# Masked graph attention with residual and layer norm: order of the SyncE queue, row length of the moved tile, and one weight product in two halves

## The chip, the cores and the metric

The kernel runs on one core of a Trainium2 chip. The metric is the device time of the program in microseconds. The profiled execution has a time of its own beside its span (first to last instruction).

## The reference

There are 32 graphs (B = 32) of 512 nodes (L) with 512 features (D), all in float32. The adjacency is an integer mask.

```
scale = 1 / sqrt(512)
Q, K, V = x @ Wq, x @ Wk, x @ Wv
sc  = where(adj == 0, -inf, (Q @ K^T) * scale)     # a row that is masked throughout: 0
out = softmax(sc) @ V
y   = x + out @ Wo + bo
result = (y - mean(y)) * rsqrt(var(y) + 1e-5) * gamma + beta
```

## The kernel before, in words

**Products and parts.** Two products of weights are made once: `m_qk` from Wq and Wk, and `m_vo` from Wv and Wo. For each graph there are then four products of 512 x 512 x 512 on TensorE: queries (`m_qk` and the transposed x), scores (queries and x), values (x and `m_vo`, so that Wo is already in them) and attend (probabilities and values). Each operand is held as a high and a low part, and a product is the sum of high-high, high-low and low-high. So a product is 4 output tiles of 128 rows, each with 4 steps over the contraction and 3 matmuls a step: 48 matmuls of 128 x 128 by 128 x 512. Every matmul loads its own weights. `near` and `far` are the two sets of four PSUM banks.

**Order on TensorE.** Ahead of the loop stand the two weight products (lines 262 to 273 of the profile's file), the queries and values of graph 0. A graph then has scores(b), queries(b+1), attend(b), values(b+1). The last two graphs are written out: scores(30), queries(31), attend(30), scores(31), values(31), attend(31). Attend waits at each of its four output tiles i for `pt_lo`, the low part of row block i of the transposed probabilities.

**The transposed probabilities.** ScalarE makes the exponentials, VectorE transposes them in blocks of 32 x 32 into `blocks` (line 432), and SyncE then moves 16 pieces of 32 partitions by 513 floats from `blocks` to `p_t[1]`, the low tile of the pair `p_t` (line 162). The 513th float of each row carries the row sum. ScalarE copies row i to the high tile (line 298, the same line for all such copies), and VectorE subtracts to get the low part in place (line 390). Both `blocks` and the low tile have four rows of `RUN_ROOM` floats in each partition; the tile `p_t` and what stands ahead of it in the order of allocation is all that TensorE reads. In the prologue the four weights borrow other tiles for their parts: Wv^T sits in `p_t`, Wo in `q_t`.

**Output.** When attend has made tile i, VectorE adds the residual (line 449) and takes moments. Ahead of the first of them it takes the reciprocals of all four row sums (line 441), so it needs all pieces. ScalarE normalises (line 316), GpSimd multiplies by gamma and adds beta (lines 560 and 563), and `out_ready` then counts. The last graph goes through a shorter chain, tile by tile, with four stores of its own (line 216).

**The SyncE queue.** It issues all transfers in program order, each after its waits. For graph b it has, in this order: the next x rows (line 166), the transposed x two graphs on (line 153), the store of the former graph's output, `store(b - 1)` (lines 169 to 172, it waits for `out_ready`), the 16 pieces of graph b (it waits for `blocks_ready`), and the next adjacency (line 156). The last graph has no loads. The adjacency becomes an additive mask on VectorE (line 399) before the next scores are masked.

Of the kernel before, what the change touches and what calls it, by code (L numbers as in the profile page):

```python
# [25 lines left out]
Q = 32  # L26
QUADS = P // Q
RUN = 512 + 1
RUN_ROOM = 512 + 32


def graph_attention(nc, xT, x, adj, wqT, wkT, wvT, wo, bo, gamma, beta, out):
    B, L, D = x.shape
    C = D // P
# [8 lines left out]
    with ExitStack() as ctx:  # L43
# [3 lines left out]
        def sem(name):  # L47
            return ctx.enter_context(nc.semaphore(name))
# [46 lines left out]
        w_hi = sem("w_hi")  # L95
        w_lo = sem("w_lo")
        m_ps = sem("m_ps")
        m_hi = sem("m_hi")
        m_lo = sem("m_lo")
        xt_hi = sem("xt_hi")  # L100
# [38 lines left out]
        w_part = [v, x_t[1], p_t, q_t]  # L139
# [10 lines left out]
        @block.sync  # L150
        def _(sp):
            def load_xt(b):
                sp.dma_start(x_t_raw[:], xT[b]).then_inc(xt_loaded, 16)

            def load_adj(b):
                sp.dma_start(adj_raw[:], adj[b]).then_inc(adj_loaded, 16)

            def move_blocks(b):
                sp.wait_ge(blocks_ready, STEPS * b + STEPS)
                for a in range(QUADS):  # L160
                    for q in range(QUADS):
                        sp.dma_start(p_t[1][Q * q:Q * q + Q, a, :RUN].bitcast(F32),  # L162
                                     blocks[Q * a:Q * a + Q, q, :RUN]).then_inc(pt_moved[a], 16)

            def load_x(b, par):
                sp.dma_start(resid[par][:], x_rows[b]).then_inc(x_loaded, 16)

            def store(b, par, first=False):
                if not first:
                    sp.wait_ge(stored, 16 * b)  # L170
                sp.wait_ge(out_ready, STEPS * b + STEPS)
                sp.dma_start(out_rows[b], y[par][:]).then_inc(stored, 16)

            def graph(b, par, ahead=2, behind=True, second=False):
                if ahead >= 1:
                    sp.wait_ge(resid_ready, STEPS * b + STEPS)
                    if behind:
                        sp.wait_ge(y_ready, STEPS * b)
                    load_x(b + 1, 1 - par)
                if ahead >= 2:  # L180
                    sp.wait_ge(xt_lo, STEPS * b + 2 * STEPS)
                    load_xt(b + 2)
                if behind:
                    store(b - 1, 1 - par, first=second)
                move_blocks(b)
                if ahead >= 1:
                    sp.wait_ge(masked, STEPS * b + STEPS)
                    load_adj(b + 1)

            for k in range(2 * C):  # L190
                for w in (2 * (k // C), 2 * (k // C) + 1):
                    c = k % C
                    sp.dma_start(w_raw[w][:, c, :], w_src[w][P * c:P * c + P, :]).then_inc(w_loaded[k], 16)
            load_xt(0)
            for row, tile in ((gamma, gamma_bc), (beta, beta_bc), (bo, bo_bc)):
                sp.dma_start(tile[:], row.rearrange("(a d) -> a d", a=1).broadcast_to([P, D])).then_inc(ln_loaded, 16)
            load_adj(0)
            sp.wait_ge(xt_lo, STEPS)
            load_xt(1)
            sp.wait_ge(w_lo, 4 * C)  # L200
            load_x(0, 0)
            graph(0, 0, behind=False)
            graph(1, 1, second=True)
            with sp.Fori(2, B - 4, 2) as b:
                graph(b, 0)
                graph(b + 1, 1)
            graph(B - 4, 0)
            graph(B - 3, 1)
            graph(B - 2, 0, ahead=1)
            graph(B - 1, 1, ahead=0)  # L210
            for i in range(R):
                if i < R - 1:
                    sp.wait_ge(last_out, i + 1)
                else:
                    sp.wait_ge(last_chunk_out, 1)
                sp.dma_start(out_rows[B - 1][:, i, :], y[1][:, i, :]).then_inc(last_stored, 16)
            sp.wait_ge(stored, 16 * (B - 1))
            sp.wait_ge(last_stored, 16 * R)

        @block.tensor  # L220
        def _(pe):
            def product(bank, a, a_cols, b, signal):

                (a_hi, a_lo), (b_hi, b_lo) = a, b
                for c in range(C):
                    pe.matmul(bank[:], a_hi[:, c, a_cols], b_hi[:, c, :], start=(c == 0), stop=False)  # L226
                    pe.matmul(bank[:], a_hi[:, c, a_cols], b_lo[:, c, :], start=False, stop=False)  # L227
                    last = pe.matmul(bank[:], a_lo[:, c, a_cols], b_hi[:, c, :], start=False, stop=(c == C - 1))  # L228
                last.then_inc(signal, 1)

            def cols(k):
                return slice(P * k, P * k + P)

            def scores(b, par, half, freed):
                pe.wait_ge(q_lo, STEPS * b + STEPS)
                pe.wait_ge(*freed)
                for i in range(R):
                    product(half[i], q_t, cols(i), x_t[par], s_ps)

            def queries(b, par, half, freed):  # L240
                pe.wait_ge(xt_lo, STEPS * b + STEPS)
                pe.wait_ge(*freed)
                for e in range(C):
                    product(half[e], m_qk, cols(e), x_t[par], q_ps)

            def values(b, par, half, freed):
                pe.wait_ge(*freed)
                for m in range(R):
                    product(half[m], x_t[par], cols(m), m_vo, v_ps)

            def attend(b, half, v_just_made=False):
                (p_hi, p_lo), (v_hi_part, v_lo_part) = p_t, v
                for i in range(R):
                    pe.wait_ge(pt_lo, STEPS * b + i + 1)
                    for j in range(R):
                        if i == 0 and v_just_made:
                            pe.wait_ge(v_lo, STEPS * b + j + 1)
                        pe.matmul(half[i][:], p_hi[:, i, cols(j)], v_hi_part[:, j, :], start=(j == 0), stop=False)  # L258
                        pe.matmul(half[i][:], p_hi[:, i, cols(j)], v_lo_part[:, j, :], start=False, stop=False)  # L259
                        done = pe.matmul(half[i][:], p_lo[:, i, cols(j)], v_hi_part[:, j, :], start=False, stop=(j == R - 1))  # L260
                    done.then_inc(o_ps, 1)

            for k in range(2):
                (a_hi, a_lo), (b_hi, b_lo) = w_part[2 * k], w_part[2 * k + 1]
                for c in range(C):
                    pe.wait_ge(w_lo, 2 * (C * k + c + 1))
                    for d in range(C):
                        bank = (near, far)[k][d]
                        pe.matmul(bank[:], a_hi[:, c, cols(d)], b_hi[:, c, :], start=(c == 0), stop=False)  # L269
                        pe.matmul(bank[:], a_hi[:, c, cols(d)], b_lo[:, c, :], start=False, stop=False)  # L270
                        done = pe.matmul(bank[:], a_lo[:, c, cols(d)], b_hi[:, c, :], start=False, stop=(c == C - 1))  # L271
                        if c == C - 1:
                            done.then_inc(m_ps, 1)
            queries(0, 0, near, freed=(m_lo, C))
            values(0, 0, far, freed=(m_lo, 2 * C))

            def graph(b, par, first=False):
                scores(b, par, near, freed=(q_lo, STEPS) if first else (y_ready, STEPS * b))
                queries(b + 1, 1 - par, far, freed=(v_lo, STEPS * b + STEPS))
                attend(b, near)  # L280
                values(b + 1, 1 - par, far, freed=(q_lo, STEPS * b + 2 * STEPS))

            graph(0, 0, first=True)
            with pe.Fori(1, B - 3, 2) as b:
                graph(b, 1)
                graph(b + 1, 0)
            graph(B - 3, 1)
            scores(B - 2, 0, near, freed=(y_ready, STEPS * (B - 2)))
            queries(B - 1, 1, far, freed=(v_lo, STEPS * (B - 1)))
            attend(B - 2, near)  # L290
            scores(B - 1, 1, far, freed=(q_lo, STEPS * B))
            values(B - 1, 1, near, freed=(y_ready, STEPS * (B - 1)))
            attend(B - 1, far, v_just_made=True)

        @block.scalar
        def _(act):
# [50 lines left out]
                high(m_qk[0][:, d, :], near[d][:], m_hi)  # L347
            split_xt(0, 0)
            for d in range(C):
                act.wait_ge(m_ps, C + d + 1)  # L350
                high(m_vo[0][:, d, :], far[d][:], m_hi)
            for e in range(C):
                high_q(0, near, e)
# [270 lines left out]
```

## Time and profile before

| | us |
|---|---|
| time, median of 2 runs (1447.41 to 1448.49) | 1447.95 |
| the profiled execution's own time | 1448.41 |
| its span | 1446.6 |
| TensorE matmul busy (6240 matmuls) | 1422.2, 98% of the span |
| VectorE busy | 772.1, 53% |
| ScalarE busy | 494.6, 34% |
| GpSimd busy | 584.2, 40% |
| a 1 MB adjacency load, issue to landing (median) | 5.0 |
| a 1 MB store of the output, issue to landing (median) | 4.4 |
| one moved piece, 64.1 KB, issue to landing (median) | 2.0 |

The durations of matmuls in the profile overlap one another, since they are pipelined: the distance from one start to the next is what a matmul costs. The starts of the timeline are in microseconds from the span's start.

### The profile page before, as it was taken

Reading aid. Unit: us, or ns where it says so; the run is one execution under the profiler, and the core shown is the slowest. Engines: PE = TensorE matmul, PEld = TensorE weight load, DVE = VectorE, ACT = ScalarE, POOL = GpSimd, SP = SyncE. Lnnn points to the kernel's source line nnn. Section 1 sums busy time; section 2 is a strip of 40 time slices with the busy share of each in tenths; the row PEclk is TensorE's granted clock in tenths of the full one; section 3 lists DMA queues with packets and bytes.
Section 4 is the critical chain, followed back from the end, with each engine's and each line's share of the span. In section 5 each row is a group of like instructions: output and inputs, shape, how many; then the busy total and the mean of one; then the engine's idle time right before and its main releaser. Section 6 shows DMA issues by size and latency. Waiting matters only on the chain.

```text
span 1446.6 us, 17723 instructions
## 1 busy us (share of the span) xinstructions
PE 1422.2 (98%) x6240; PEld 1175.2 (81%) x6240; DVE 772.1 (53%) x1629; ACT 494.6 (34%) x920; POOL 584.2 (40%) x518
## 2 busy tenths in 40 slices
PE   8999999999999999999999999999999999999994
PEld 6888888888888888888888888888888888888883
DVE  5455554555554555554555544555545555545554
ACT  4333333333333333233333243333243333242331
POOL 1153335553335553345543345543345543345514
PEclk9999999999999999999999999999999999999998
DMA  6233424333433343433343333334343334343322
GB/s 254 75 129 117 145 88 129 116 132 116 131 101 120 122 136 116 120 112 115 124 136 119 110 123 112 124 126 131 98 134 109 123 118 143 90 142 102 102 59 88
DMA packets 70386, 173.09 MB, mean 120 GB/s; under 512 B 10592, under 2 KB 10592, under 8 KB 62176
## 3 DMA queue, kind: packets, MB, share of 16 engines
q1 hardware_dynamic: 70368, 172.86, 36.8%
q8 instruction: 10, 0.16, 0.0%
q14 instruction: 8, 0.07, 0.0%
HBM read 105.64 MB, written 33.55 MB: 96 GB/s over the span
## 4 chain that ended last, share of the span: by engine, by line
PE 94%; SPq 1%; DVE 1%; issue 1%; POOL 1%; DMA 1%; ACT 0%; POOLq 0%; DVEq 0%
PE bank L228 23%; PE bank L227 23%; PE bank L226 23%; PE bank L259 8%; PE bank L260 8%; PE bank L258 8%; SPq L162 1%; PE bank L269 1%; PE bank L270 1%; PE bank L271 1%; DMA adj_raw<-in_adj 0%; POOL y L560 0%; POOL y L563 0%; DVE y L449 0%; DVE stats L417 0%
## 5 line engine op out<-in xcount | busy, mean ns | idle before, releaser
L550 POOL TENSOR_TENSOR var_eps<-mean_var,eps 128x4 f32<-128x4 f32 x31 | 18.5, 598 | 763.8 <-DVE mean_var L420 763.8
L258 PE MATMUL bank<-v_hi,p_t_hi 128*128 128x512 f32 x512 | 200.1, 391 | 8.4 <-DVE p_t_lo L390 8.4
L260 PE MATMUL bank<-v_hi,p_t_lo 128*128 128x512 f32 x512 | 201.7, 394 | 0.0
L259 PE MATMUL bank<-v_lo,p_t_hi 128*128 128x512 f32 x512 | 201.5, 394 | 0.0
L316 ACT ACTIVATE y<-y,neg_mean_rstd,rstd 128x512 f32<-128x512 f32 x124 | 91.0, 805 | 317.3 <-POOL neg_mean_rstd L555 317.3
L226 PE MATMUL bank<-x_t_hi,m_qk_hi 128*128 128x512 f32 x512 | 199.2, 389 | 0.0
L227 PE MATMUL bank<-x_t_lo,m_qk_hi 128*128 128x512 f32 x512 | 199.2, 389 | 0.0
L228 PE MATMUL bank<-x_t_hi,m_qk_lo 128*128 128x512 f32 x512 | 199.2, 389 | 0.0
L226 PE MATMUL bank<-m_vo_hi,x_t_hi 128*128 128x512 f32 x512 | 199.2, 389 | 0.0
L227 PE MATMUL bank<-m_vo_lo,x_t_hi 128*128 128x512 f32 x512 | 199.2, 389 | 0.0
L226 PE MATMUL bank<-x_t_hi,q_t_hi 128*128 128x512 f32 x512 | 199.2, 389 | 0.0
L227 PE MATMUL bank<-x_t_lo,q_t_hi 128*128 128x512 f32 x512 | 199.2, 389 | 0.0
L228 PE MATMUL bank<-x_t_hi,q_t_lo 128*128 128x512 f32 x512 | 199.2, 389 | 0.0
L228 PE MATMUL bank<-m_vo_hi,x_t_lo 128*128 128x512 f32 x512 | 199.2, 389 | 0.0
L310 ACT ACTIVATE probs<-bank,neg_max 128x512 f32<-128x512 f32 x128 | 88.4, 690 | 285.5 <-DVE neg_max L412 285.5
L412 DVE CUSTOM_DVE_ANT_0 bank<-bank,adj_raw 128x512 f32<-128x512 f32 x128 | 89.0, 695 | 168.1 <-issue 168.1
L546 POOL TENSOR_TENSOR resid<-resid,bo_bc 128x512 f32<-128x512 f32 x128 | 162.5, 1306 | 36.0 <-DMA resid<-in_x 36.0
L560 POOL TENSOR_TENSOR y<-y,gamma_bc 128x512 f32<-128x512 f32 x124 | 156.6, 1297 | 35.7 <-ACT y L316 35.7
L390 DVE TENSOR_TENSOR q_t_lo<-bank,q_t_hi 128x512 fp32r<-128x512 f32 x128 | 88.3, 689 | 135.2 <-ACT q_t_hi L298 135.2
L390 DVE TENSOR_TENSOR v_lo<-bank,v_hi 128x512 fp32r<-128x512 f32 x128 | 82.8, 686 | 143.7 <-ACT v_hi L298 143.7
L563 POOL TENSOR_TENSOR y<-y,beta_bc 128x512 f32<-128x512 f32 x124 | 156.2, 1294 | 0.0
L390 DVE TENSOR_TENSOR p_t_lo<-p_t_lo,p_t_hi 128x512 fp32r<-128x512 f32 x128 | 88.6, 693 | 119.6 <-ACT p_t_hi L298 119.2
(67 smaller groups left out, 2125.0 us busy)
## 6 DMA issues: line engine op xcount, KB each, us to landing
p_t_lo<-blocks SPq DMA_DIRECT2D x512, 64.1 KB, 2.0
x_t_raw<-in_xT SPq DMA_DIRECT2D x32, 1024.0 KB, 4.8
adj_raw<-in_adj SPq DMA_DIRECT2D x32, 1024.0 KB, 5.0
resid<-in_x SPq DMA_DIRECT2D x32, 1024.0 KB, 5.3
out_y<-y SPq DMA_DIRECT2D x31, 1024.0 KB, 4.4
resid<-in_wqT SPq DMA_DIRECT2D x4, 256.0 KB, 3.8
resid<-in_wkT SPq DMA_DIRECT2D x4, 256.0 KB, 4.0
y<-in_wvT SPq DMA_DIRECT2D x4, 256.0 KB, 5.6
```

The source lines that it names most:

```text
L226: pe.matmul(bank[:], a_hi[:, c, a_cols], b_hi[:, c, :], start=(c == 0), stop=False)
L227: pe.matmul(bank[:], a_hi[:, c, a_cols], b_lo[:, c, :], start=False, stop=False)
L228: last = pe.matmul(bank[:], a_lo[:, c, a_cols], b_hi[:, c, :], start=False, stop=(c == C - 1))
L258: pe.matmul(half[i][:], p_hi[:, i, cols(j)], v_hi_part[:, j, :], start=(j == 0), stop=False)
L259: pe.matmul(half[i][:], p_hi[:, i, cols(j)], v_lo_part[:, j, :], start=False, stop=False)
L260: done = pe.matmul(half[i][:], p_lo[:, i, cols(j)], v_hi_part[:, j, :], start=False, stop=(j == R - 1))
L316: act.activation(y[par][:, i, :], y[par][:, i, :], ACT.Identity, bias=neg_mean_rstd[:, par, i:i + 1], scale=rstd[:, par, i:i + 1]).then_in ...
L390: dve.tensor_tensor(dst, src, high_part.bitcast(F32), ALU.subtract).then_inc(signal, 1)
L412: dve.tensor_tensor_reduce(half[i][:], half[i][:], mask_add[:, i, :], -SCALE, 3.0e38, ALU.add, ALU.min, neg_max[:, par, i:i + 1]).then_inc ...
L546: pool.tensor_tensor(resid[par][:, i, :], resid[par][:, i, :], bo_bc[:], ALU.add).then_inc(resid_ready, 1)
L560: pool.tensor_tensor(y[par][:, i, :], y[par][:, i, :], gamma_bc[:], ALU.mult).then_inc(scaled, 1)
L563: pool.tensor_tensor(y[par][:, i, :], y[par][:, i, :], beta_bc[:], ALU.add).then_inc(out_ready, 1)
```

## The change

Three things are changed. In the SyncE queue the store of the former graph's output moves from ahead of the 16 pieces to behind the load of the next adjacency. `RUN_ROOM`, the length of a row in `blocks` and in the low tile of `p_t`, goes from 544 to 576 floats. The second weight product (`m_vo`) is made in two passes over the contraction, each for 256 of the 512 columns, with a semaphore of its own; ScalarE waits for the second pass of a tile before it copies the tile.

```diff
-RUN_ROOM = 512 + 32
+RUN_ROOM = 512 + 64
...
+        vo_side = sem("vo_side")
...
-                if behind:
-                    store(b - 1, 1 - par, first=second)
                 move_blocks(b)
                 if ahead >= 1:
                     sp.wait_ge(masked, STEPS * b + STEPS)
                     load_adj(b + 1)
+                if behind:
+                    store(b - 1, 1 - par, first=second)
...
+            (a_hi, a_lo), (b_hi, b_lo) = w_part[2:]
+            for side in (slice(0, D // 2), slice(D // 2, D)):
                 for c in range(C):
-                    pe.wait_ge(w_lo, 2 * (C * k + c + 1))
+                    pe.wait_ge(w_lo, 2 * (C + c + 1))
                     for d in range(C):
-                        bank = (near, far)[k][d]
-                        pe.matmul(bank[:], a_hi[:, c, cols(d)], b_hi[:, c, :], start=(c == 0), stop=False)
-                        pe.matmul(bank[:], a_hi[:, c, cols(d)], b_lo[:, c, :], start=False, stop=False)
-                        done = pe.matmul(bank[:], a_lo[:, c, cols(d)], b_hi[:, c, :], start=False, stop=(c == C - 1))
+                        bank = far[d][:, side]
+                        pe.matmul(bank, a_hi[:, c, cols(d)], b_hi[:, c, side], start=(c == 0), stop=False)
+                        pe.matmul(bank, a_hi[:, c, cols(d)], b_lo[:, c, side], start=False, stop=False)
+                        done = pe.matmul(bank, a_lo[:, c, cols(d)], b_hi[:, c, side], start=False, stop=(c == C - 1))
                         if c == C - 1:
-                            done.then_inc(m_ps, 1)
+                            done.then_inc(vo_side, 1)
...
-                act.wait_ge(m_ps, C + d + 1)
+                act.wait_ge(vo_side, C + d + 1)
```

The first weight product keeps its 48 matmuls of 512 columns and its semaphore.

## Rows read from the trace of the kernel before

**Rows 1.** The page: busy time of each engine, share of the span, instructions.

```profile
PE 1422.2 (98%) x6240; PEld 1175.2 (81%) x6240; DVE 772.1 (53%) x1629; ACT 494.6 (34%) x920; POOL 584.2 (40%) x518
```

**Rows 2.** Waits of TensorE: us in total, times, longest us.

```profile
PE bank L258 <- DVE p_t_lo L390: 8.4, 1, 8.4
PE bank L269 <- DVE x_t_lo L390: 6.3, 1, 6.3
```

**Rows 3.** Timeline of TensorE, last graph: start us, duration us, instruction, idle before.

```profile
1415.27 0.39 PE L228 MATMUL bank<-m_vo_hi,x_t_lo 128*128 128x512 f32 x1
1424.10 0.79 PE L258 MATMUL bank<-v_hi,p_t_hi 128*128 128x512 f32 x1 [8.44 <-DVE p_t_lo L390]
...
1436.52 0.40 PE L260 MATMUL bank<-v_hi,p_t_lo 128*128 128x512 f32 x1
```

**Rows 4.** Timeline of the SyncE queue, graphs 30 and 31.

```profile
1374.42 10.02 SPq L162 DMA_DIRECT2D p_t_lo<-blocks  x16
...
1417.25 0.39 SPq L172 DMA_DIRECT2D out_y<-y  x1
1417.69 11.42 SPq L162 DMA_DIRECT2D p_t_lo<-blocks  x16
```

**Rows 5.** Timeline of ScalarE and VectorE, graphs 30 and 31.

```profile
1385.93 0.63 ACT L298 ACTIVATE p_t_hi<-p_t_lo 128x512 fp32r<-128x512 f32 x1 [1.48 <-DMA p_t_lo<-blocks]
...
1406.43 0.71 DVE L432 STREAM_TRANSPOSE blocks<-probs 128x512 f32<-128x512 f32 x1 [0.28 <-ACT probs L310]
...
1430.55 0.63 ACT L298 ACTIVATE p_t_hi<-p_t_lo 128x512 fp32r<-128x512 f32 x1 [1.92 <-DMA p_t_lo<-blocks]
```

**Rows 6.** Waits of the SyncE queue: us in total, times, longest us.

```profile
SPq L162 <- DVE blocks L432: 225.1, 31, 9.1
SPq L171 <- POOL y L563: 221.2, 17, 32.1
```

**Rows 7.** Timeline of VectorE, the last graph's last output tile.

```profile
1439.30 0.74 DVE L449 SCALAR_TENSOR_TENSOR y<-bank,row_inv,resid 128x512 f32<-128x512 f32 x1
```

**Rows 8.** Timeline of TensorE, attend of graph 30: each group's first matmul, then the next phase.

```profile
1382.75 0.39 PE L258 MATMUL bank<-v_hi,p_t_hi 128*128 128x512 f32 x1
...
1385.47 0.39 PE L258 MATMUL bank<-v_hi,p_t_hi 128*128 128x512 f32 x1
...
1388.24 0.39 PE L258 MATMUL bank<-v_hi,p_t_hi 128*128 128x512 f32 x1
...
1390.96 0.39 PE L258 MATMUL bank<-v_hi,p_t_hi 128*128 128x512 f32 x1
...
1393.74 0.39 PE L226 MATMUL bank<-x_t_hi,q_t_hi 128*128 128x512 f32 x1
```

**Rows 9.** Groups of instructions by line and shape: busy us, mean ns, idle before.

```profile
L260 PE MATMUL bank<-v_hi,p_t_lo 128*128 128x512 f32 x512 | 201.7, 394 | 0.0
...
L226 PE MATMUL bank<-x_t_hi,m_qk_hi 128*128 128x512 f32 x512 | 199.2, 389 | 0.0
```

**Rows 10.** Stretch after the stall: length, busy us by engine, PEclk, DMA share, GB/s.

```profile
1424.00:1427.30 3.30, 3.20 (x8) 2.52 (x9) 1.34 (x3) 0.63 (x1) 0.00 (x0) 0.50 0.43 104
```

**Rows 11.** Timeline of the SyncE queue and VectorE, a middle graph: adjacency and mask.

```profile
730.16 0.51 SPq L156 DMA_DIRECT2D adj_raw<-in_adj  x1
...
743.60 1.22 DVE L399 TENSOR_SCALAR adj_raw<-adj_raw 128x2048 f32<-128x2048 int32 x1
```

**Rows 12.** Timeline of TensorE: first matmul of the second weight product, first one behind it.

```profile
19.45 0.39 PE L269 MATMUL bank<-q_t_hi,p_t_hi 128*128 128x512 f32 x1
...
30.43 0.39 PE L226 MATMUL bank<-x_t_hi,m_qk_hi 128*128 128x512 f32 x1
```

**Rows 13.** Timeline of TensorE's weight loads: second product, and after the stall.

```profile
19.45 0.19 PEld L270 LDWEIGHTS bank<-q_t_lo,p_t_hi 128*128 128x128 f32 x1
...
1424.26 0.33 PEld L259 LDWEIGHTS bank<-v_lo,p_t_hi 128*128 128x128 f32 x1
1424.69 0.33 PEld L260 LDWEIGHTS bank<-v_hi,p_t_lo 128*128 128x128 f32 x1
```

More of the change, by code:

```diff
@@ L261, in attend @@
                     done.then_inc(o_ps, 1)
-            for k in range(2):
-                (a_hi, a_lo), (b_hi, b_lo) = w_part[2 * k], w_part[2 * k + 1]
+            (a_hi, a_lo), (b_hi, b_lo) = w_part[:2]
+            for c in range(C):
+                pe.wait_ge(w_lo, 2 * (c + 1))
+                for d in range(C):
+                    pe.matmul(near[d][:], a_hi[:, c, cols(d)], b_hi[:, c, :], start=(c == 0), stop=False)
+                    pe.matmul(near[d][:], a_hi[:, c, cols(d)], b_lo[:, c, :], start=False, stop=False)
+                    done = pe.matmul(near[d][:], a_lo[:, c, cols(d)], b_hi[:, c, :], start=False, stop=(c == C - 1))
+                    if c == C - 1:
+                        done.then_inc(m_ps, 1)
+            (a_hi, a_lo), (b_hi, b_lo) = w_part[2:]
+            for side in (slice(0, D // 2), slice(D // 2, D)):
                 for c in range(C):
-                    pe.wait_ge(w_lo, 2 * (C * k + c + 1))
+                    pe.wait_ge(w_lo, 2 * (C + c + 1))
                     for d in range(C):
-                        bank = (near, far)[k][d]
-                        pe.matmul(bank[:], a_hi[:, c, cols(d)], b_hi[:, c, :], start=(c == 0), stop=False)
-                        pe.matmul(bank[:], a_hi[:, c, cols(d)], b_lo[:, c, :], start=False, stop=False)
-                        done = pe.matmul(bank[:], a_lo[:, c, cols(d)], b_hi[:, c, :], start=False, stop=(c == C - 1))
+                        bank = far[d][:, side]
+                        pe.matmul(bank, a_hi[:, c, cols(d)], b_hi[:, c, side], start=(c == 0), stop=False)
+                        pe.matmul(bank, a_hi[:, c, cols(d)], b_lo[:, c, side], start=False, stop=False)
+                        done = pe.matmul(bank, a_lo[:, c, cols(d)], b_hi[:, c, side], start=False, stop=(c == C - 1))
                         if c == C - 1:
-                            done.then_inc(m_ps, 1)
+                            done.then_inc(vo_side, 1)
             queries(0, 0, near, freed=(m_lo, C))
```

## The prediction, before the result was known

> **What bounds the kernel now.** I read the busy shares first: TensorE is busy for 1422.2 us, 98% of the span [rows 1]. So time can only be had where it waits, or where one of its instructions takes longer than it need. The list of waits names two of its stalls: 6.3 us at the start for the first weights, and 8.4 us for the low half of the transposed probabilities [rows 2]; none of the graphs between has one. The timeline puts the second ahead of the last graph's attend: a matmul begins at 1415.27, the next at 1424.10 [rows 3].
>
> The SyncE queue says why. For graph 30 its 16 pieces went out from 1374.42 on, but for graph 31 only from 1417.69 on, right behind the store of the former output at 1417.25 [rows 4]. The blocks of graph 31 were ready at 1407.14 (a transpose that begins at 1406.43 and takes 0.71) [rows 5]. In the waits of that queue the pieces waited for blocks 31 times out of 32, and the longest wait for the scaled output is 32.1 us [rows 6]: in 31 graphs the store is long issued when the blocks come, and in the last one alone it holds the pieces back.
>
> What ends last is not TensorE, though: its last matmul begins at 1436.52 [rows 3], while VectorE takes up the last output tile at 1439.30 [rows 7], since the first output waited for all four moved rows (the inverse sums read all four). So the end hangs on the last piece, and the 8.4 us are not the gain.
>
> The third place is inside the attends. The four groups of 12 matmuls (one moved row i each) begin at 1382.75, 1385.47, 1388.24 and 1390.96, and the next phase at 1393.74: 2.72, 2.77, 2.72 and 2.78 us [rows 8]. Rows 1 and 3 cost 0.053 us more than rows 0 and 2 (of 0.05 and 0.06 as rounded). Over all 32 attends the low-part matmul has a mean of 394 ns against 389 ns of other phases [rows 9], so this is no matter of one graph.
>
> **The change part by part.**
>
> Pieces first, last graph. With the blocks ready at 1407.14 the first piece goes out at about 1407.17 (0.03 is my allowance for the signal) instead of 1417.69: 10.52 us. For graph 30, with no store right ahead, the ScalarE copy of row 3 began 11.51 us after the first issue (1385.93 less 1374.42); in graph 31, with 1 MB just ahead, it took 12.86 us (1430.55 less 1417.69) [rows 4, 5]: 1.35 us more. The copy of row 3 so comes at 1418.68 instead of 1430.55, **11.87 us** earlier, and the output chain behind it shifts by as much if nothing else is then late. What is late next is TensorE: with row 0 there in time it goes on at 1415.27 + 0.227 = 1415.50 and begins its last matmul 47 x 0.2267 = 10.65 us later, at 1426.15, done by 1426.54; VectorE takes the last tile at 1439.30 - 11.87 = 1427.43, so it stays behind TensorE by 0.9 us and the full 11.87 count. The lower clock after the stall (granted 0.50, the level of 1.2 GHz, from 1424.00 to 1427.30 [rows 10]) goes too, but brings nothing of its own, since that attend was not the last to finish. The store of graph 30 waits until 1417.25 as before, now behind pieces that are all issued by then; its 1 MB, which lands in 4.4 us by the page, is out long before the last chunks. Bounds of this term: at least the 8.4 us of the stall, at most 12.8 (TensorE's 0.9 us more).
>
> Pieces first, other graphs. The store moves behind the 16 pieces and the load of the next adjacency. It finds its data ready there, as it did earlier [rows 6], so SyncE waits for nothing new. What is queued behind it, the next graph's loads, was behind it before. The adjacency is issued at 730.16 and its mask is made at 743.60 [rows 11]: 13.4 us, which cover the page's 5.0 us for that load even with the 4.4 us of the store on top. TensorE has no stall there that could shrink: I take 0 for 30 graphs. Were the cover gone, each microsecond of a late mask would cost 30.
>
> Rows of 576 floats. Row i of the low half now starts at 2304 i bytes instead of 2176 i. The rows of 2.72 us start at 0 and 4352, those of 2.77 and 2.78 at 2176 and 6528. The dear rows lie 128 bytes past a multiple of 256, the cheap rows on one; with the 512-byte steps of the column blocks the cheap starts cover every multiple of 256 modulo 2048, so the new starts (2304, 4608, 6912) have only remainders that were cheap. The tile's own start stays, since only it and tiles allocated behind it grow. Gain: 2 x 0.053 = 0.107 us an attend; the last attend is hidden behind VectorE, which leaves 31 x 0.107 = **3.3 us**. Bounds: 0 (it was not the start that mattered), or 3.3 lost, if the tile's start were shifted and all four rows were dear. I take the gain: every new start is matched by a cheap one.
>
> The product in halves. 48 matmuls of 512 columns become 96 of 256, with 48 more weight loads. Now it runs from 19.45 to 30.43: 10.98 us [rows 12]. No row shows a matmul of 256 columns. The lower end is half a full one, 0.1133, or 10.88 us in all; the upper, a price that doesn't depend on columns, is 0.2267, or 21.8 us (+10.8). Between them, the load in the cold: the second load starts 0.16 us after the first matmul's recorded start, and the third 0.43 us on [rows 3, 13], so a load holds its matmul up by about 0.16 us where nothing hides it: 96 x 0.16 = 15.4 us (+4.4). The 0.43 is 512 columns at 1.2 GHz; at 2.4 GHz they take 0.2133, and 0.0133 is left in each 0.2267 that isn't columns. The dear rows say that this rest belongs to the weight load: with one of three loads from a dear start, a group of three grows by just 0.053 / 4 = 0.0133. So a half costs 0.1067 + 0.0133 = 0.120 us, and 96 of them 11.52 us: **+0.5 us**. I take this, near the lower end, since a load at the full clock starts with the matmul before it and is over (0.19) within its 0.2267 [rows 13], and since at the full clock the cold 0.16 should shrink. The first half asks for the last parts of the weights 4 us sooner than now; TensorE's only early stall is at its very first matmul [rows 2], so I count no wait there. Its first finished tile has 9 halves behind it instead of 9 full matmuls, so the copies begin 0.54 + 9 x 0.107 = 1.5 us later; TensorE has 48 x 0.2267 = 10.9 us of the first queries to work on meanwhile.
>
> The Trainium skill ("TensorE: Matmul & The Clock Gate", section "Back-to-back issue gap") gives columns / 2.4 plus 2.5 ns for a warm matmul, an estimate of 0.109 us for 256 columns, by which the sum would be 1.0 us lower; its 0.216 for 512 disagrees with the 0.2267 here, and the trace decides.
>
> **The sum.** -11.87 - 3.31 + 0.54 = -14.64 us. Against the profiled execution's 1448.41 this is 1433.8; the median of the two runs lies 0.46 lower, so 1433.3.
>
> **The rivals.**
> - Loads bind the halves at 0.16: the cold start speaks for it, the clock against; 1433.3 + 3.8 = 1437.1.
> - Halves cost as much as full matmuls: for it, that no narrower one is seen here; against it, the 0.43 at the lower clock, which grows with columns over clock. 1433.3 + 10.2 = 1443.5.
> - Slower than before: the weight load can't run beside a matmul, so each half pays both, 0.19 + 0.107 = 0.297 us, or 28.5 us (+17.5): 1450.3. It decides from 0.2725 us a half on, where (10.98 + 15.18) / 96 eats the whole gain. Against it: the full matmuls start 0.2267 apart though 0.19 and 0.2133 add up to 0.40. The Trainium skill has this rule (same page, "Part 3: Packing small matmuls", "The mechanism": loads overlap matmuls in flight only where the row group differs); the trace here disagrees.
> - The new row length brings nothing (1436.6), or makes all rows dear (1439.9).
> - The last graph gives only the stall, 8.4 us, because the end then hangs on TensorE or a late store: 1436.8.
>
> **How the numbers follow.** Forecast 0.68, for 1431.5 to 1435; loads at 0.16 0.10; row length 0.06; stall only 0.06; full price 0.06; slower 0.04. The forecast's own range and the cases up to 1437.1 hold 0.88, so 1431 to 1438 is the range, a little beyond both. All cases lie within 2% of 1447.95 (29 us, about what a measurement of this kernel can tell from no change): within 2% 0.98, and 0.01 for either side.
>
> **What would show it.** No stall ahead of the last attend; its 16 pieces issued from some 10 us earlier in relation to TensorE, with the store behind them; four groups of 2.72 us in every attend; the second product at 11.5 us in 96 matmuls 0.120 apart. Wrong would be: a new wait of TensorE in the middle graphs (a late mask or pieces), halves more than 0.16 us apart, or groups of 2.77 us left over.

## The result, and the profile after

The changed kernel takes 1434.24 us (median of 2 runs, 1434.03 to 1434.44) against 1447.95: a ratio of 0.9904, with a 95% interval of 0.9881 to 0.9928. Forecast were 1433.3 us and a range of 1431 to 1438; that the two kernels lie within 2% of each other was given 0.98. The profiled execution took 1434.03 us with a span of 1432.2; as before, some 1.8 us lie around the span.

Line numbers have grown by 1 in the SyncE part, by 1 in the products and by 10 on the other engines. The waits of TensorE, which answer to [rows 2], have one row left:

```profile
PE bank L268 <- DVE x_t_lo L400: 6.1, 1, 6.1
```

The stall of 8.4 us ahead of the last attend is gone. The timeline of TensorE there (start, duration, instruction; to be held against [rows 3]) shows the last values matmul, the first of the attend and the last:

```profile
1411.69 0.39 PE L229 MATMUL bank<-m_vo_hi,x_t_lo 128*128 128x512 f32 x1
1411.92 0.39 PE L259 MATMUL bank<-v_hi,p_t_hi 128*128 128x512 f32 x1
...
1422.79 0.39 PE L261 MATMUL bank<-v_hi,p_t_lo 128*128 128x512 f32 x1
```

The SyncE queue, a middle graph and the last one (for [rows 4] and [rows 11]):

```profile
728.26 0.52 SPq L157 DMA_DIRECT2D adj_raw<-in_adj  x1
729.12 0.41 SPq L173 DMA_DIRECT2D out_y<-y  x1
...
1403.58 11.07 SPq L163 DMA_DIRECT2D p_t_lo<-blocks  x16
1414.76 0.52 SPq L173 DMA_DIRECT2D out_y<-y  x1
```

The last pieces now go out as soon as their blocks are there, and the store behind them. VectorE and ScalarE in the same stretches (for [rows 5], [rows 7] and [rows 11]): the mask, the last transpose, the copy of row 3, the last output tile.

```profile
741.62 1.22 DVE L409 TENSOR_SCALAR adj_raw<-adj_raw 128x2048 f32<-128x2048 int32 x1
...
1402.84 0.71 DVE L442 STREAM_TRANSPOSE blocks<-probs 128x512 f32<-128x512 f32 x1 [0.28 <-ACT probs L320]
...
1416.16 0.63 ACT L308 ACTIVATE p_t_hi<-p_t_lo 128x512 fp32r<-128x512 f32 x1 [1.95 <-DMA p_t_lo<-blocks]
...
1424.91 0.74 DVE L459 SCALAR_TENSOR_TENSOR y<-bank,row_inv,resid 128x512 f32<-128x512 f32 x1
```

In the waits of the SyncE queue the wait for the scaled output ([rows 6], 32.1 us at most) has vanished, and all 32 groups of pieces wait for their blocks:

```profile
SPq L163 <- DVE blocks L442: 616.0, 32, 22.9
```

The attend of graph 30 (for [rows 8]) has four equal groups, 2.71 or 2.72 us as rounded:

```profile
1379.28 0.39 PE L259 MATMUL bank<-v_hi,p_t_hi 128*128 128x512 f32 x1
...
1381.99 0.39 PE L259 MATMUL bank<-v_hi,p_t_hi 128*128 128x512 f32 x1
...
1384.71 0.39 PE L259 MATMUL bank<-v_hi,p_t_hi 128*128 128x512 f32 x1
...
1387.43 0.39 PE L259 MATMUL bank<-v_hi,p_t_hi 128*128 128x512 f32 x1
...
1390.15 0.39 PE L227 MATMUL bank<-x_t_hi,q_t_hi 128*128 128x512 f32 x1
```

The second product (for [rows 12]) runs from 18.62 to 30.13, its matmuls 0.12 apart:

```profile
18.62 0.28 PE L279 MATMUL bank<-q_t_hi,p_t_hi 128*128 128x256 f32 x1
...
30.13 0.40 PE L227 MATMUL bank<-x_t_hi,m_qk_hi 128*128 128x512 f32 x1
```

With these rows the 14.4 us between the two spans can be shared out. The first matmul starts 0.19 us sooner (6.07 instead of 6.26), and the first product, which is not changed, takes 12.55 instead of 13.19 us. Its first 12 matmuls take 4.37 instead of 4.98: the first of them come 0.43 us apart, though the granted clock stands at 1.00 from 6 to 11 us in both profiles. This differs from one execution to the next (4.19 to 5.29 in the traces of all runs). The second product takes 11.51 instead of 10.98. From its end to the last values matmul, called the middle stretch below, it is 1381.56 instead of 1384.84 us. From there to the end of the span it is 20.5 instead of 31.3. So -0.19 - 0.64 + 0.53 - 3.28 - 10.8 = -14.4.

### The profile page after: what moved, and what is told of

It reads as the page before. It is cut to its first block, busy times and chain, and to the rows that moved or that the text cites. A ratio compares the mean times of both kernels' runs of the same rounds, so it can differ in the third digit from the quotient of the medians.

```text
span 1432.2 us, 17819 instructions
## 1 busy us (share of the span) xinstructions
PE 1417.1 (99%) x6288; PEld 1174.6 (82%) x6288; DVE 771.3 (54%) x1629; ACT 493.6 (34%) x920; POOL 584.9 (41%) x518
## 4 chain that ended last, share of the span: by engine, by line
PE 95%; SPq 1%; DVE 1%; issue 1%; DMA 1%; POOL 0%; ACT 0%; POOLq 0%; DVEq 0%; ACTq 0%
PE bank L227 23%; PE bank L228 23%; PE bank L229 23%; PE bank L261 8%; PE bank L260 8%; PE bank L259 8%; SPq L163 1%; DMA adj_raw<-in_adj 0%; PE bank L268 0%; DVE y L459 0%; DVE stats L427 0%; PE bank L269 0%; PE bank L270 0%; DVE blocks L442 0%; PE bank L281 0%
```

## The experiments

Below, rows of 544 floats, the old order of the queue and the second product in 48 matmuls stand unless the text says otherwise. "16 issues" is the time from the start of the first to the start of the last of the pieces of graph 31. Each group of runs stood beside runs of the kernel before on the same chip (medians 1448.35, 1448.16 and 1448.06).

**One part at a time.** The order of the queue alone:

```diff
-                if behind:
-                    store(b - 1, 1 - par, first=second)
                 move_blocks(b)
...
                     load_adj(b + 1)
+                if behind:
+                    store(b - 1, 1 - par, first=second)
```

> Only the order of the SyncE queue is changed (pieces, adjacency, then the former output's store); rows of 544 floats and the whole second product as before. Theory A (a 1 MB store just ahead had slowed the issue of the last pieces): 11.9 us less than before, some 1436.1, with the 16 pieces of graph 31 issued in 9.4 us from first to last. Theory B (that issue is slow in the last graph whatever stands ahead): 10.8 us less, some 1437.2, with 10.5 us from first to last. Rival C (only TensorE's stall counts): 8.4 us less, 1439.5. TensorE without a stall in the middle graphs in all three, and groups of 2.72, 2.77, 2.72 and 2.77 us in each attend.

Measured: 1436.79 us, 11.6 below 1448.35 (ratio 0.9918, 0.9904 to 0.9931). The chain that ended last (start, duration, what) shows the last transpose and then the first issues of the last pieces:

```profile
1406.83 0.72 DVE blocks L432
1407.55 0.02 issue
1407.57 0.52 SPq L162
1408.09 0.04 issue
1408.13 0.59 SPq L162
1408.73 0.05 issue
1408.78 0.58 SPq L162
...
1411.89 0.38 issue
```

The first issues follow one another at 0.56 and 0.65 us, and all 16 take 9.7. In the kernel before, the second and the third behind the store were long, and all 16 took 10.8:

```profile
1417.69 0.51 SPq L162
...
1418.25 1.35 SPq L162
...
1419.64 0.96 SPq L162
```

So theory A holds for the larger part: the 1 MB store just ahead had cost 1.1 of the 1.35 us (the copy of row 3 begins 11.76 us after the first issue, not 12.86), and the full shift of the chain counts, not TensorE's stall. The 9.7 us are still 0.3 more than theory A's 9.4. They hold a pause of 0.38 us, the last row of the chain above, which graph 30 of the kernel before, the source of the 9.4, does not have. The pause stands among the last 16 issues of the kernel before too, so it is no work of the store. In each of eight traces, those of the kernel before and of the changed kernel among them, it ends 0.65 to 0.66 us ahead of a load of 8 KB of program (queue q14); that it is SyncE's own program is likely and was not tried.

The same move in the last graph alone:

```diff
-                if behind:
+                if behind and ahead >= 1:
                     store(b - 1, 1 - par, first=second)
                 move_blocks(b)
...
                     load_adj(b + 1)
+                elif behind:
+                    store(b - 1, 1 - par, first=second)
```

> The store is moved behind the pieces in the last graph only; all other graphs, the row length and the products as before. If the gain of the queue is the last graph's alone: the same time as the run with the order changed in all graphs, within 0.5 us. Rival (the other 30 graphs gain or lose by the order): a difference from that run that grows with the graphs, 30 times what one shows in its distance from graph to graph (43.63 us before).

Measured: 1436.91 us, within 0.12 of the other, and the middle stretch is 1384.84 us in both, as in the kernel before. The order in the 30 graphs between is worth nothing, as forecast, and costs nothing.

The row length alone, `RUN_ROOM = 512 + 64`:

> Only the row length is changed, 544 to 576 floats; the queue and the products as before. If the start of a row's weight loads sets their price: all four groups of an attend 2.72 us, 31 x 0.107 = 3.3 us less, and 0.1 us less in the second product, some 1444.5; the last graph's stall stays at about 8.4 us. Rival (the groups of 2.77 us come of something else that the whole change removed, such as the store's or the adjacency's traffic beside the attend): still 2.77 us in rows 1 and 3, no change in time, 1447.9.

Measured: 1444.84 us, 3.5 less (0.9975, 0.9965 to 0.9985). In the trace the middle stretch is 1381.53 us, 3.31 less, and the second product 0.1 less.

Halves alone (the products and their semaphore as in the whole change, `RUN_ROOM = 512 + 32`, the old order):

> Only the second product is made in halves; rows of 544 floats and the queue as before. If each load adds a fixed 0.0133 us (0.0267 from a dear start, one load in three of every second group): 96 halves take 96 x 0.120 + 4 x 0.053 = 11.73 us instead of 10.98, so 0.75 us more, some 1448.7. Rival (the product isn't on the path, its time is taken up by what follows): 11.73 us in the trace but no change in the distance from the first matmul to the last graph's end.

Measured: 1448.9 us, 0.55 more, not told apart from no change (1.0004, 0.9995 to 1.0013). The product went from 19.16 to about 30.6 in the trace, 0.5 us more, and the middle stretch stays at 1384.85, so the product is on the path and the rival falls. But there are no dear groups. Its first groups of 12 begin here:

```profile
19.16 0.28 PE L279 MATMUL bank<-q_t_hi,p_t_hi 128*128 128x256 f32 x1
...
20.60 0.28 PE L279 MATMUL bank<-q_t_hi,p_t_hi 128*128 128x256 f32 x1
...
22.03 0.28 PE L279 MATMUL bank<-q_t_hi,p_t_hi 128*128 128x256 f32 x1
```

That is 1.44 and 1.43 us for rows 0 and 1, where 1.44 and 1.49 were expected. The mechanism of a fixed addition per load was in doubt. The three parts add up to -11.56 - 3.51 + 0.55 = -14.5 us. The whole change took off 13.7 by its medians, 0.8 less; the late pieces below explain that much.

**What makes a row dear.** Rows of 608 floats, `RUN_ROOM = 512 + 96`, and of 528, `RUN_ROOM = 512 + 16`:

> Rows of 608 floats instead of 544, nothing else. The step is 2432 bytes, so rows 1 and 3 start 128 bytes past a multiple of 256, as with 544. If the start decides: groups of 2.72, 2.77, 2.72, 2.77 us in every attend and the time of before, within 0.5 us. Rival (longer rows, or a greater distance between them, are what helped at 576): four groups of 2.72 us and 3.4 us less.

> Rows of 528 floats instead of 544, nothing else. The step is 2112 bytes, so rows 1, 2 and 3 start 64, 128 and 192 bytes past a multiple of 256. If any start off a multiple of 256 bytes is dear: 2.72, 2.77, 2.77, 2.77 us, an attend of 11.04 us and 31 x 0.053 = 1.7 us more than before. Rival (only 128 bytes past is dear, 64 is the step that counts): 2.72, 2.72, 2.77, 2.72 us and 1.7 us less.

608 gave 1448.65 us (one run), the time of before, with a middle stretch of 1384.84 us as before: longer rows by themselves bring nothing. 528 gave 1450.76 us (one run), 2.6 more than the kernel before beside it. Its middle stretch is 1386.71 us, 1.9 more, where 1.7 were expected; the rest lies mostly in the first product, which is not changed. An attend of the 528 run in the timeline of TensorE, first matmul of each group:

```profile
729.77 0.39 PE L258 MATMUL bank<-v_hi,p_t_hi 128*128 128x512 f32 x1
...
732.49 0.39 PE L258 MATMUL bank<-v_hi,p_t_hi 128*128 128x512 f32 x1
...
735.25 0.39 PE L258 MATMUL bank<-v_hi,p_t_hi 128*128 128x512 f32 x1
...
738.04 0.39 PE L258 MATMUL bank<-v_hi,p_t_hi 128*128 128x512 f32 x1
...
740.80 0.39 PE L226 MATMUL bank<-m_vo_hi,x_t_hi 128*128 128x512 f32 x1
```

2.72, 2.76, 2.79 and 2.76 us: three dear rows of four. So every start tried off a multiple of 256 bytes, counted from the tile's start (64, 128 and 192 past), is dear. The groups of instructions tell 576 and 608 apart in one line each (the low-part matmul; 390 and not 389 in the first, since the last attend there begins at the lower level of 1.2 GHz, granted 0.50 from 1421.40 to 1424.40):

```profile
L260 PE MATMUL bank<-v_hi,p_t_lo 128*128 128x512 f32 x512 | 199.8, 390 | 0.0
```

```profile
L260 PE MATMUL bank<-v_hi,p_t_lo 128*128 128x512 f32 x512 | 201.7, 394 | 0.0
```

**What a narrow matmul costs.** The second product in four passes of 128 columns, with rows of 544 floats:

```diff
-            for side in (slice(0, D // 2), slice(D // 2, D)):
+            for side in [slice(P * k, P * k + P) for k in range(C)]:
...
-                act.wait_ge(vo_side, C + d + 1)
+                act.wait_ge(vo_side, 3 * C + d + 1)
```

> The second product in four passes of 128 columns (192 matmuls), rows of 544 floats and the queue as before. If each load adds a fixed 0.0133 us to its matmul's columns: 128 columns take 0.067 us, the product 12.8 us, 1.8 us more than before. Rival (at half width the loads already set the pace, since halves took 0.1194 us each with rows of 544 floats, with no dear groups): still near 0.12 us a matmul, 23 us in all, 12 us more than before.

Measured: 1459.62 us (one run), 11.5 more; the product takes 21.4 instead of 11.0. The second and third groups of 12 matmuls begin here:

```profile
21.01 0.28 PE L279 MATMUL bank<-q_t_hi,p_t_hi 128*128 128x128 f32 x1
...
22.35 0.27 PE L279 MATMUL bank<-q_t_hi,p_t_hi 128*128 128x128 f32 x1
```

1.34 us, or 0.112 for each matmul of a quarter of the columns, against 0.120 for a half and 0.2267 for all. A fixed addition to the columns falls: it would have made 0.067. So there is a floor near 0.11 us for a matmul of 128 columns with its weight load, and halves lie just above it. Two of the loads:

```profile
22.06 0.19 PEld L280 LDWEIGHTS bank<-q_t_lo,p_t_hi 128*128 128x128 f32 x1
22.17 0.19 PEld L281 LDWEIGHTS bank<-q_t_hi,p_t_lo 128*128 128x128 f32 x1
```

They start 0.11 us apart and are recorded at 0.19 us each, so their records overlap. The Trainium skill ("TensorE: Matmul & The Clock Gate", section "LDWEIGHTS (loading the stationary operand)") gives a weight load its columns / 1.2, an estimate of 0.107 us for 128. The 0.112 from start to start lies near that, the recorded 0.19 does not; that the load sets the floor is likely, but not shown.

**Why the last pieces were 1 us late.** In the changed kernel the 16 issues took 10.5 us again although no store stood ahead of them. Its chain:

```profile
1403.58 0.52 SPq L163
1404.11 0.04 issue
1404.15 1.34 SPq L163
1405.49 0.05 issue
1405.54 0.59 SPq L163
```

The second issue alone takes 1.34 us. Of all DMA queues in the stretch from 1403 to 1406, one packet is not the kernel's own data (queue, kind: packets, MB, share of the 16 DMA engines):

```profile
q8 instruction: 1, 0.02, 2.0%
```

It is a load of 16 KB of program. Such loads come about 29 us apart in the stretches that are written out, the time of 128 full matmuls, and in the runs with halves they lie elsewhere than without; so I took them for TensorE's program, which halves make longer by 48 matmuls and their loads. Graph 30 of the changed kernel, with such a load at 1375.12, has a long issue too (shortest, median and longest in ns), while that graph of the kernel before has none above 592 ns:

```profile
L163 SPq DMA_DIRECT2D p_t_lo<-blocks x16: 517/591/1691, 1370.9 to 1381.5; - x16
```

There it cost nothing, since TensorE did not come to wait. Two kernels put the theory to the test. First, the whole change without halves:

```diff
-RUN_ROOM = 512 + 32
+RUN_ROOM = 512 + 64
...
-                if behind:
-                    store(b - 1, 1 - par, first=second)
                 move_blocks(b)
...
+                if behind:
+                    store(b - 1, 1 - par, first=second)
```

> The whole change without the halves: rows of 576 floats and the new order of the queue, the second product in 48 matmuls. By the sum of the single runs (11.6 and 3.5 us less): 1433.3. If the 1.39 us that the second of the last 16 issues took in the changed kernel came of an instruction load of TensorE that the halves' longer program had moved into it: the 16 issues 9.7 us from first to last, as in the run with the order alone, and the time 1.0 us and the halves' 0.6 us below the changed kernel's sum. Rival (that issue is slow by itself when rows have 576 floats): 10.5 us from first to last again, 1434.3.

Measured: 1433.57 us, with the 16 issues in 9.7 us. Second, the changed kernel with more instructions at the head of TensorE's program:

```diff
+            for _ in range(48):
+                pe.wait_ge(const_ready, 3)
             (a_hi, a_lo), (b_hi, b_lo) = w_part[:2]
```

> The changed kernel with 48 more wait instructions at the head of TensorE's program (on constants that are long ready, in the 6 us in which TensorE has nothing to do). They change no work; they only move the places of TensorE's program at which the next 16 KB of it are loaded. If the long second issue of the last 16 pieces (1.39 us) came of the load that began at 1404.17: that load comes some 5 us earlier, the pieces go out in 9.7 us from first to last, and the time falls by some 0.8 us, to about 1433.4. Rival (the long issue is the halves' or the row length's own): 10.5 us from first to last and 1434.2 again.

> The changed kernel once more, to stand beside the two others on one chip: 1434.2, with 10.5 us from the first to the last of the 16 issues if the load of TensorE's program falls on them every time; some 0.8 us less, with 9.7 us, if that was an accident of one execution.

> Rows of 576 floats and the new order, without the halves, once more: below the changed kernel by the halves' 0.6 us and the instruction load's 0.8 us, some 1.2 us less if both theories hold, 0.6 if only the first does, and 0.6 below the shifted kernel.

| on one chip | us | runs from ... to | 16 issues |
|---|---|---|---|
| the changed kernel again | 1435.02 | 1434.36 to 1435.67 | 10.7 |
| with 48 waits at TensorE's head | 1433.56 | 1433.21 to 1434.58 | 9.7 |
| without halves | 1432.87 | 1432.48 to 1433.87 | 9.7 |

In the trace of the changed kernel again the second issue is long once more:

```profile
1405.59 1.57 SPq L163
```

In the shifted run the load has moved ahead of the pieces. It comes at 1402.9; against the pieces that is 2.6 us earlier than in the changed kernel, less than the 5 us expected but enough. The SyncE queue's pieces begin at 1404.94:

```profile
1404.94 10.30 SPq L163 DMA_DIRECT2D p_t_lo<-blocks  x16
```

and the packet of program stands in the list of queues for 1402 to 1404.9, no longer beside them:

```profile
q8 instruction: 1, 0.02, 2.0%
```

The wait instructions do no work, and the 16 issues fell by 1.0 us; the time fell by 1.5 us, of which the trace accounts for that 1.0. That the load's place made the long issue is shown by moving it; that it is TensorE's program follows from what moved it, instructions added to TensorE alone. The version without halves has the lowest median, 1.0% below the kernel before (0.9897, 0.9881 to 0.9914) and 2.1 us below the changed kernel beside it. The load and the halves account for 1.7 of these 2.1: 1.0 us in the last graph, and 0.6 in the second product (10.88 instead of 11.51). What is left over in both comparisons is within the scatter of the first product, which no run changed and which took between 12.35 and 13.84 us.

## Why the prediction was right, point by point

- **The last graph.** Forecast 11.87 us, measured 10.8 in the whole change and 11.6 with the order alone. The mechanism held: pieces at 1403.58, as soon as the last transpose ends at 1403.55; no stall; VectorE behind TensorE at the end (its last tile at 1424.91, TensorE's last matmul over at 1423.18). The term was mis-sized by 1.1 us at one step, "with no store right ahead, the ScalarE copy of row 3 began 11.51 us after the first issue": it took 12.58 us (1403.58 to 1416.16). Some 0.8 of it is the second issue, 1.34 instead of 0.59 us, since the halves' longer program brought a load of it there; without that load the step took 11.8. The other 0.3 is the pause among the last 16 issues, which graph 30, the measure taken for the last graph, did not have. The prediction put the whole 1.35 us between the two graphs down to the store; the store had 1.1 of it.
- **The other graphs.** Forecast 0, measured 0 by the pair of runs with one graph and all graphs changed. The cover was used but not used up: the page's median landing of the adjacency rose from 5.0 to 6.7 us and that of the store from 4.4 to 8.4, and the mask still came 13.4 us after the issue (728.26 to 741.62).
- **Rows of 576 floats.** Forecast 3.31, measured 3.28 in the trace; the runs with 608 and 528 floats show that it is the start against multiples of 256 bytes and not the length.
- **Halves.** Forecast +0.54, measured +0.53. The size came out, the reason given for it did not: "The dear rows say that this rest belongs to the weight load" led to a price of columns plus 0.0133, and more from a dear start. The quarters (0.112 instead of 0.067) and the missing dear groups in halves contradict that, so that 0.120 was right is in part luck. The rival "Loads bind the halves at 0.16" had a floor that does not depend on the columns. One shows, at 128 columns, and it is lower, some 0.11. Whether a half's 0.120 is set by its columns or by that floor, which lies only 0.008 below, stays open. What the halves cost beside their own 0.5 us, the moved program load (0.8 and 1.0 us in the two traces), no step had.
- The 0.83 us at the start (first matmul and first product) were no part of the change; without them the profiled execution would stand at 1434.9 instead of the 1433.8 forecast for it, which is the 1.1 us of the late pieces. That the profiled execution came within 0.3 us of the forecast is luck.

## What to carry to other kernels

When one engine is busy throughout, look for the one graph whose order differs from the rest: the last, where nothing comes after to hide a queue that waits. Follow the chain past the busy engine's stall to what ends last, because the stall's length is not the gain. And compare the starts of like instructions from one row of a tile to the next. Here a step of 0.05 us in a group of 12 was a matter of where rows start; padding them to a multiple of 256 bytes removed it and cost no time, while longer rows off such a multiple brought nothing.

## What the runs showed of the hardware that had not been expected

- A TensorE matmul with its own load of 128 x 128 takes 0.2267 us for 512 columns, 0.120 for 256 and 0.112 for 128, at the full clock (granted 1.00).
- Weights that start off a multiple of 256 bytes from their tile's start (64, 128 and 192 past were tried) cost a group of 12 full matmuls, four of them with such loads, 0.04 to 0.07 us; with 256 columns and fewer no such cost showed. Why narrow matmuls escape it stays open.
- A load of 16 KB of one engine's program can stretch another engine's DMA issue from 0.59 to 1.34 us, and to 1.69 in another graph. In the changed kernel's trace every issue of SyncE above 0.8 us (five, up to 1.70) falls on such a load. So instructions added to one engine in the prologue moved the end of the kernel by 1 us.
